# Rotary halves crossed by ScalarE instead of swap transfers, and the probability exchange split into parts issued from two engines

### Which function is being tuned?

```python
def _rotate_half(x):
    x1, x2 = jnp.split(x, 2, axis=-1)
    return jnp.concatenate((-x2, x1), axis=-1)
...
q = (h @ wq + bq).reshape(b, s, H, HD).transpose(0, 2, 1, 3)
k = (h @ wk + bk).reshape(b, s, H, HD).transpose(0, 2, 1, 3)
v = (h @ wv + bv).reshape(b, s, H, HD).transpose(0, 2, 1, 3)
...
q = q * cos + _rotate_half(q) * sin
k = k * cos + _rotate_half(k) * sin
scores = jnp.einsum('bhqd,bhkd->bhqk', q, k) / math.sqrt(HD)
scores = jnp.where(causal[None, None], scores, jnp.finfo(jnp.float32).min)
probs = jax.nn.softmax(scores.astype(jnp.float32), axis=-1).astype(q.dtype)
out = jnp.einsum('bhqk,bhkd->bhqd', probs, v)
out = out.transpose(0, 2, 1, 3).reshape(b, s, H * HD)
return out @ wo + bo
```

### What was edited?

The bias activation writes its bank in two instructions of 64 partitions each, the upper half of the bank into the lower half of the buffer and the other way round, so that the swapped copy is there without a DMA; the buffer has four slots instead of two of each kind, and all swaps go. The exchange of the first half is issued by ScalarE, in `head` between the high part of bank 0 and the exponent of tile 5. That of the second half stays with SyncE and is issued in two parts: the blocks of key tiles 0 to 3, then those of 4 to 7, of which `near_outputs` alone waits for the latter. The order inside `head` changes on TensorE, ScalarE and VectorE. Left out of the diff below: the removal of the swaps from SyncE's start and end.

```diff
--- before.py
+++ after.py
@@ -170,7 +170,7 @@
         nothing = prob_b[:, 0, 0:P]
         out_st = prob_b[:, :, :].rearrange("p a (t d) -> p (a t) d", d=D)
         work = sb("work", [P, 7, CH])
-        qb, qs, qc = work[:, 0:2, :], work[:, 2:4, :], work[:, 4:7, :]
+        qs, qc = work[:, 0:4, :], work[:, 4:7, :]
         gelu = work[:, 0:2, :]
         be2 = work[:, 4:6, :].rearrange("p a (e n) -> p (a e) n", n=D)
         attn_st = work[:, 0:4, :]
@@ -291,8 +291,7 @@
         qk_mm = event("qk_mm", all4)
         first_hi = event("first_hi", all4[:8])
         first_lo = event("first_lo", all4[:8])
-        qb_done = event("qb_done", heads4)
-        swapped = [event(f"swapped_{s}", [(u, x) for u, x in heads4 if x % 2 == s], 32) for s in range(2)]
+        crossed = event("crossed", heads4)
         sin_done = event("sin_done", heads4)
         cos_done = event("cos_done", heads4)
         rope_done = event("rope_done", heads4)
@@ -307,7 +306,7 @@
         pT_cleared = sem("pT_cleared")
         t_copied = event("t_copied", t_groups)
         turn_done = event("turn_done", [(u, i) for u in TURNED for i in range(NT)])
-        exchanged = [event(f"exchanged_{c}", [(u,) for u in TURNED], 4 * 16) for c in range(NC)]
+        exchanged = [event(f"exchanged_{part}", [(u,) for u in TURNED], 4 * 16) for part in range(3)]
         first_mm = event("first_mm", first4)
         pv_mm = event("pv_mm", outs2)
         o_hi = event("o_hi", outs2)
@@ -436,9 +435,6 @@
             n = shared[use]
             return ps_m[:, n, :] if n < 2 else ps_t[:, n - 2, :]
 
-        def swap_of(u, x):
-            return swapped[x % 2]
-
         def ring3(u, x):
             return (4 * (u - 2) + x) % 3
 
@@ -696,6 +692,7 @@
 
             def near_outputs(u):
                 pe.wait_ge(v_copied.sem, v_copied.at(values_of(u), 3))
+                pe.wait_ge(exchanged[2].sem, exchanged[2].at(u))
                 for j in range(TC, NT):
                     last = block_product(u, 1, j, j == NT - 1)
                 last.then_inc(pv_mm.sem, pv_mm.up(u, 1))
@@ -909,28 +906,29 @@
                 n = u + 1
                 v_next = values_of(u) + 1
                 project_q(n, 0)
+                project_q(n, 1)
                 scores(u, 4)
-                scores(u, 5)
-                project_q(n, 1)
                 if by_blocks(u - 1):
                     far_outputs(u - 1, 0)
-                scores(u, 6)
-                project_q(n, 2)
-                scores(u, 7)
+                scores(u, 5)
                 if by_blocks(u - 1):
                     far_outputs(u - 1, 1)
+                scores(u, 6)
+                if by_blocks(u - 1):
                     near_outputs(u - 1)
+                scores(u, 7)
+                project_v(v_next, 2 * half_of(u))
+                out_project(u - 1, 1, 0)
+                scores(n, 0)
+                project_q(n, 2)
+                scores(n, 1)
+                out_project(u - 1, 1, 1)
                 project_q(n, 3)
                 early_outputs(u)
-                out_project(u - 1, 1, 0)
-                scores(n, 0)
-                out_project(u - 1, 1, 1)
-                scores(n, 1)
-                project_v(v_next, 2 * half_of(u))
+                project_v(v_next, 2 * half_of(u) + 1)
                 scores(n, 2)
+                scores(n, 3)
                 out_project(u, 0, 0)
-                scores(n, 3)
-                project_v(v_next, 2 * half_of(u) + 1)
                 out_project(u, 0, 1)
 
 
@@ -1211,11 +1209,21 @@
                 if u == 2 and x == 0:
                     act.wait_ge(bqk_done, 1)
                 act.wait_ge(qk_mm.sem, qk_mm.at(u, x))
-                before = q_before(u, x, 2)
+                before = q_before(u, x, 4)
                 if before:
-                    act.wait_ge(swap_of(*before).sem, swap_of(*before).at(*before))
-                act.activation(qb[:, x % 2, :], m_bank("q", u, x), ACT.Identity,
-                               bias=bqk[:, j, head_:head_ + 1]).then_inc(qb_done.sem, qb_done.up(u, x))
+                    act.wait_ge(rope_done.sem, rope_done.at(*before))
+                half, bank = HD // 2, m_bank("q", u, x)
+                act.activation(qs[0:half, x, :], bank[half:HD], ACT.Identity, bias=bqk[half:HD, j, head_:head_ + 1])
+                act.activation(qs[half:HD, x, :], bank[0:half], ACT.Identity,
+                               bias=bqk[0:half, j, head_:head_ + 1]).then_inc(crossed.sem, crossed.up(u, x))
+
+            def exchange_early(u):
+                act.wait_ge(turn_done.sem, turn_done.at(u, TC - 1))
+                act.wait_ge(pv_mm.sem, pv_mm.at(u - 1, 0))
+                source, to = (x.rearrange("p (g n) -> p g n", g=4) for x in (turned[0], moved[0]))
+                for g in range(4):
+                    act.dma_start(to[:, g, :], source[g * Q4:(g + 1) * Q4, :, :]).then_inc(exchanged[0].sem, 16)
+                exchanged[0].up(u)
 
             def high_qk(u, x):
                 j, c = QK_JC[x]
@@ -1449,30 +1457,31 @@
                 if r == 3:
                     high_qk_weights(p + 1, 1)
                 add_bias(n, 0)
+                add_bias(n, 1)
                 exponent(u, 4)
-                add_bias(n, 1)
+                high_qk(n, 0)
+                exchange_early(u)
                 exponent(u, 5)
-                exponent(u, 6)
-                add_bias(n, 2)
-                exponent(u, 7)
-                high_qk(n, 0)
+                high_qk(n, 1)
                 if by_blocks(u - 1):
                     high_o(u - 1, 1)
-                high_qk(n, 1)
+                exponent(u, 6)
+                copy_values(v_next, 2 * half_of(u))
+                exponent(u, 7)
+                add_bias(n, 2)
+                exponent(n, 0)
                 add_bias(n, 3)
-                high_o(u, 0)
-                exponent(n, 0)
                 if r == 0:
                     high_o_weights(p, 1)
                 if r == 3:
                     high_o_weights(p + 1, 0)
+                high_o(u, 0)
+                exponent(n, 1)
                 high_qk(n, 2)
-                copy_values(v_next, 2 * half_of(u))
-                exponent(n, 1)
+                copy_values(v_next, 2 * half_of(u) + 1)
                 exponent(n, 2)
                 high_qk(n, 3)
                 exponent(n, 3)
-                copy_values(v_next, 2 * half_of(u) + 1)
 
 
             def ends():
@@ -1802,7 +1811,7 @@
                 head_ = 2 * pair_of(u) + h
                 if u == 2 and x == 0:
                     dve.wait_ge(rope_ld, 32)
-                dve.wait_ge(qb_done.sem, qb_done.at(u, x))
+                dve.wait_ge(crossed.sem, crossed.at(u, x))
                 before = q_before(u, x, 3)
                 if before:
                     dve.wait_ge(qk_lo_done.sem, qk_lo_done.at(*before))
@@ -1851,7 +1860,8 @@
                 elif (u, i) == (TURNED[0], TC):
                     dve.wait_ge(pv_mm.sem, pv_mm.at(u - 1, 1))
                 elif i % TC == 0:
-                    dve.wait_ge(exchanged[c].sem, exchanged[c].at(u - 1))
+                    for part in ((0,), (1, 2))[c]:
+                        dve.wait_ge(exchanged[part].sem, exchanged[part].at(u - 1))
                 to = turned[c].rearrange("p (g j i q) -> p j i g q", g=4, i=TC, q=Q4)[:, 0:i + 1, i % TC, :, :]
                 blocks = probs(i).rearrange("p (j g k) -> p j g k", g=4, k=Q4)
                 dve.transpose(out=to, in_=blocks).then_inc(turn_done.sem, turn_done.up(u, i))
@@ -2069,47 +2079,47 @@
                     turn_probs(u, 1)
                     turn_probs(u, 2)
                     turn_probs(u, 3)
+                rotate(n, 0)
                 row_max(u, 4)
-                rotate(n, 0)
+                rotate(n, 1)
                 invert(u, 0)
                 row_max(u, 5)
                 if r == 2:
                     low_qk_weights(p + 1, 0)
                 if r == 3:
                     low_qk_weights(p + 1, 1)
-                rotate(n, 1)
                 turn_probs(u, 4)
                 row_max(u, 6)
                 turn_probs(u, 5)
-                row_max(u, 7)
-                rotate(n, 2)
-                turn_probs(u, 6)
-                turn_probs(u, 7)
                 if by_blocks(u - 1):
                     low_o(u - 1, 1)
+                row_max(u, 7)
+                turn_probs(u, 6)
+                row_max(n, 0)
+                accumulate(u - 1, 1, 0)
+                turn_probs(u, 7)
+                rotate(n, 2)
+                accumulate(u - 1, 1, 1)
+                row_max(n, 1)
                 rotate(n, 3)
-                accumulate(u - 1, 1, 0)
-                row_max(n, 0)
-                invert(u, 1)
-                row_max(n, 1)
                 low_o(u, 0)
                 if by_blocks(n):
                     turn_probs(n, 0)
-                accumulate(u - 1, 1, 1)
                 row_max(n, 2)
+                row_max(n, 3)
```

(64 more changed lines are left out.)

### What did one profiled run look like?

The page is one execution under the profiler, slowest core; times in us unless marked ns, Lnnn a source line. Parts: engine busy times, 40 slices in busy tenths (PEclk is TensorE's granted clock), DMA queues, the critical chain, the costliest instruction groups (busy, mean ns, idle before and its releaser), DMA issues.

```text
span 1184.8 us, 17045 instructions
## 1 busy us (share of the span) xinstructions
PE 1081.6 (91%) x5636; PEld 869.5 (73%) x5636; DVE 756.2 (64%) x1725; ACT 711.2 (60%) x1248; POOL 634.1 (54%) x516
## 2 busy tenths in 40 slices
PE   9999979989889998998899989898898997999997
PEld 8998867767667766776676767666676676878897
DVE  7544467666666766666676667665666663655786
ACT  5556856555555655565555656555556553687766
POOL 2226755555545554555455545554455453785766
PEclk9999989999999999999999999998999998999999
DMA  4001367676667766776676667666776774221102
GB/s 166 1 7 52 121 122 163 141 163 136 137 144 163 150 145 142 165 152 143 144 169 143 148 139 168 141 141 135 161 147 138 155 149 99 48 68 62 36 1 72
DMA packets 65527, 144.42 MB, mean 122 GB/s; under 512 B 9376, under 2 KB 13600, under 8 KB 65440
## 3 DMA queue, kind: packets, MB, share of 16 engines
q1 hardware_dynamic: 65296, 143.30, 54.1%
q10 hardware_dynamic: 144, 0.03, 0.0%
HBM read 17.47 MB, written 4.19 MB: 18 GB/s over the span
## 4 chain that ended last, share of the span: by engine, by line
PE 45%; DMA 19%; SPq 12%; issue 11%; POOL 8%; ACT 4%; DVE 0%; POOLq 0%; ACTq 0%; DVEq 0%
DMA we<-pT 18%; PE ps_m L493 13%; PE ps_t L680 12%; PE ps_s L493 12%; SPq L2583 9%; POOL work L2314 2%; POOL work L2318 2%; PE ps_m L656 2%; PE ps_m L672 2%; POOL qk_lo L2325 2%; PE ps_t L643 2%; ACT work L1217 1%; SPq L2575 1%; SPq L2574 1%; PE ps_m L680 1%
## 5 line engine op out<-in xcount | busy, mean ns | idle before, releaser
L2314 POOL TENSOR_TENSOR work<-work,rope 128x512 f32<-128x512 f32 x128 | 164.7, 1287 | 373.8 <-DMA work<-work 352.1
L1266 ACT ACTIVATE prob_b<-ps_s,nmax 128x640 f32<-128x640 f32 (+3 forms) x136 | 219.5, 1614 | 221.4 <-DVE nmax L1842 221.1
L1842 DVE CUSTOM_DVE_ANT_0 ps_s<-ps_s,causal 128x128 f32<-128x128 f32 (+7 forms) x272 | 206.5, 760 | 171.4 <-PE ps_s L493 167.8
L680 PE MATMUL ps_t<-we,values 128*128 128x512 f32 (+3 forms) x432 | 186.1, 578 | 80.3 <-DMA we<-pT 80.3
L680 PEld LDWEIGHTS ps_t<-we,values 128*128 128x128 f32 x432 | 84.8, 202 | 159.9 <-issue 149.2
L2325 POOL TENSOR_TENSOR qk_lo<-work,qk_hi 128x512 fp32r<-128x512 f32 x128 | 164.6, 1300 | 36.9 <-ACT qk_hi L1223 36.7
L2318 POOL TENSOR_TENSOR work<-work 128x512 f32<-128x512 f32 x128 | 165.2, 1290 | 10.0
L493 PE MATMUL ps_s<-qk_hi 128*128 128x384 f32 (+5 forms) x384 | 153.6, 400 | 6.0 <-POOL qk_lo L2325 5.4
L1857 DVE STREAM_TRANSPOSE pT<-prob_b 128x640 f32<-128x640 f32 (+1 forms) x112 | 116.6, 1041 | 54.1 <-DMA we<-pT 37.0
L493 PE MATMUL ps_s<-qk_lo,qk_hi 128*128 128x384 f32 (+5 forms) x384 | 135.0, 351 | 0.0
L493 PE MATMUL ps_s<-qk_hi,qk_lo 128*128 128x384 f32 (+5 forms) x384 | 133.8, 348 | 0.0
(11 more groups left out here) (244 smaller groups left out, 2620.6 us busy)
## 6 DMA issues: line engine op xcount, KB each, us to landing
we<-pT SPq DMA_DIRECT2D x112, 512.0 KB, 8.8
work<-work SPq DMA_DIRECT2D x256, 128.0 KB, 2.4
early_pT<-shared_ln SPq DMA_DIRECT2D x112, 256.0 KB, 5.5
wst<-in_head_qk SPq DMA_DIRECT2D x16, 256.0 KB, 3.4
acc<-in_x_tiles SPq DMA_DIRECT2D x8, 256.0 KB, 8.0
wo_st<-in_L_ffn_wo SPq DMA_DIRECT2D x16, 128.0 KB, 3.8
wst<-in_pair_v SPq DMA_DIRECT2D x8, 256.0 KB, 4.5
x_rows<-acc SPq DMA_DIRECT2D x4, 512.0 KB, 3.6
```

The source lines that it names most:

```text
L680: return pe.matmul(out, values[:, s, j, h * HD:(h + 1) * HD], probs_, start=j == 0, stop=last)
L1266: act.activation(to, scores_, ACT.Exp, bias=nmax[:, u % 2, i:i + 1], scale=-1.0, accum_out=rsum[:, u % 2, i:i + 1]).then_inc(exp_done.sem, ...
L1842: dve.tensor_tensor_reduce(s, s, causal[:, T - (i + 1) * P:T], -1.0, ABOVE_ALL, ALU.add, ALU.min, accum_out=nmax[:, u % 2, i:i + 1]).then_ ...
L2314: pool.tensor_tensor(qs[:, x % 2, :], qs[:, x % 2, :], sin_t[:, c * CH:(c + 1) * CH], ALU.mult).then_inc(sin_done.sem, sin_done.up(u, x))
```

### What were the times without the change?

| | |
|---|---|
| median of 3 runs | 1187.75 us (1182.06 to 1193.07) |
| profiled execution | 1186.58 us, span 1184.8 us, granted TensorE clock 0.963 |
| busy: TensorE, VectorE, ScalarE, GpSimd | 1081.6 us (91%), 756.2 us (64%), 711.2 us (60%), 634.1 us (54%) |
| DMA traffic | 144.42 MB, mean 122 GB/s |

### What did the forecast say?

TensorE was taken as the bound, losing mostly 87 us of exchange waits. Less 1 to 2 us a unit given back for ScalarE, the net was 42 to 84 us, likeliest about 60: 1128 us, range 1085 to 1185.

### Faster or slower?

New time over old: 0.9117, so faster.

The changed kernel takes 1082.26 us (median of 4 runs, 1081.16 to 1082.38) against 1186.06 us for the kernel before (median of 4 runs): ratio 0.9117, 95% interval 0.9072 to 0.9162, some 104 us less.

What follows compares the result with a forecast made beforehand.

Steps and rivals of the forecast that it cites:

- the split: Second half's exchange, split by key tiles: the first PV products wait for half the bytes only; no separate gain given.
- the wait and its cause: TensorE's PV products wait 87 us for the second half's exchange, queued behind the fourth bank's swap; nearly all should go.
- the swap in front of the exchange: SyncE's queue: with the fourth bank's swap gone, the second half's exchange can start about 3 us sooner.
- the data come 5 us or more sooner: Second half's exchange: earlier start and split bring its data to TensorE 5 us or more ahead of before.
- The step that failed: TensorE's waits in the repeated head stage: nearly all of 87 us expected to go, with no clock term.
- ScalarE's price: ScalarE's extra activations and exchange issues in each unit delay tile 5's exponent and tile 7's scores: 1 to 2 us given back.
- the net of 42 to 84 us: Whole gain over 28 units of the head stage, at 1.5 to 3 us a unit; about 60 us likeliest.
- The second bias activation of each bank: ScalarE, each bank: two activations of about 0.69 us instead of one, some 2.8 us a unit.

### Why was the prediction wrong?

The prediction was 1128 us, with a range of 1085 to 1185 us; measured were 1082.26 us.

**Main cause of the outcome.** TensorE waited for the second half's probability exchange, 87.1 us in 28 units, because SyncE, which issues in program order, had the rotary swap of the fourth bank in front of it. The last transpose of the half was done 3.0 us on average (84 us in all) before the exchange could start. With the swaps gone the start follows 0.03 us behind the transpose. The kernel before with that one thing changed, ScalarE writing the halves crossed, took 1078.44 us: all of the gain, without the split, the new order or the second queue. Its wait for the exchange is 8.8 us, and its exchange takes about as long as before (7.79 us for four issues against 7.66, 8.7 us from issue to landing against 8.8).

**Right: the wait and its cause.** The prediction read the 87 us as the bound, named the swap in front of the exchange as 3 us of delay, and expected nearly all of the wait to go. After the change 2.1 us are left. Its estimate that the data come 5 us or more sooner holds too: the first of them had landed 17.9 us after the last transpose before, and 8.0 us after it now.

**Not needed in the old order: the split.** The prediction also counted on PV products (the products of probabilities and values) that wait for half the bytes. With the exchange unsplit and the old order of work nine tenths of the wait were gone as well. The split and the new order together are worth about 16 us: 1078.44 us without them, 1062.33 us with them, both with the first half's exchange on SyncE. The new order uses the split: TensorE comes for the data 10.8 us after the last transpose, by an estimate some 4 us before an unsplit exchange would have landed (14.5 us with the swaps out).

**The step that failed: the clock was left out of the sum.** The prediction took a wait to cost its own length. It costs more. Behind 21 of the 28 waits the PV matmuls ran at up to 1194 ns instead of 592, so at 1.2 instead of 2.4 GHz, and the scores after them were slow too; the four products of one unit took 3.34 us after a 2.84 us wait, at a granted clock of 0.56, where 1.88 us is usual. When the waits went, the granted clock rose from 0.963 to 0.994 and TensorE's busy time for the same work fell from 1081.6 to 1048.3 us, 33 us that no term of the sum held. The clock accounts for it by an estimate: a mean of 0.963 over 1184.8 us is some 88 us at the lower clock, 0.994 over 1080.4 us some 13 us, and the 75 us between lose half, 37 us. Filling part of the wait with 2.6 us of throw-away matmuls a unit made the kernel before 25 us faster (1160.74 us, ratio 0.9785), with the products still starting as their data landed. This is what the Trainium skill describes on its page "TensorE: Matmul & The Clock Gate", section "HAM oscillation — how this bites in real kernels": in the kernel that it tells of, waits for a DMA between bursts of matmuls make each next burst start cold, that is, at the lower clock. The trace here agrees for 21 of the 28 waits, at up to 1194 against 592 ns; behind the other 7 the products ran at the usual pace.

**The other mis-sized term: ScalarE's price.** 1 to 2 us a unit, 28 to 56 us, were given back for it. (Taken from the 87 us of waiting, that is a gain of 31 to 59 us; the net of 42 to 84 us was set higher than its own terms give. With the 33 us of the clock put in they give 64 to 92 us, still less than 104.) Moving the first half's issues from ScalarE to SyncE brings the kernel after from 1082.26 to 1062.33 us, so they cost 20 us, 0.7 us a unit. The mechanism was the forecast one: the issues hold ScalarE for some 4 us, the exponent of tile 5 starts some 3.5 us late, and TensorE waits for it. But it waits less than forecast: 4.1 us once at the start of the stage, 1.1 to 1.2 us in every fourth unit, and some 0.3 us at most in the others. The second bias activation of each bank, also counted, cost nothing that can be measured: with it alone in the kernel, TensorE waits 1.1 us in all for exponents.

**The sum as it should have been:** 85 us of waits for the exchange gone, 33 us of faster matmuls, 15 us of new waits for the exponent: 103 us, against 104 measured. The new waits reach into the 33 us as well: with the issues back on SyncE the waits fall by 13.6 us and the busy time by another 7.5 us, which makes the 20 us. At least part of the 7.5 us is the clock again, which was 0.50 in the 3 us behind the wait of 4.1 us; in the rest of the stage it stayed at 1.00.

**On the second queue.** The Trainium skill ("Perfetto Trace Analysis", section "DMA Optimizations") says that balancing DMAs over the engines that can issue them may help where the generation of descriptors, which keeps the issuing engine busy, is the bottleneck. The exchange's issues on SyncE looked like that before, 9% of the span in the chain of work that ended last. Here the second engine took 20 us away from the gain, because it was not free: ScalarE has 803 us of work in 1080. One queue held both halves once the swaps were out of it.

### What carries over to other kernels?

Where an engine waits for a transfer, compare the end of the work that feeds the transfer with the moment of its issue; what stands between them in the issuing engine's program can be moved or removed, and that gap times its count is a first estimate of the waiting that can go (here 84 of 87 us). Where the waiting engine is TensorE, add what the matmuls behind the wait lose to the lower clock: read their longest duration against their median. Before an issue is put on a compute engine, ask which of its next results another engine needs.

### What did the runs show of the hardware?

- Behind 21 of TensorE's 28 waits for the exchange the trace shows it at the lower clock (PV matmuls of up to 1194 ns), and behind 7 at the full one: a wait of 2.84 us had slow products behind it, one of 2.71 us in the unit before had not. With filler matmuls in the waits the products behind them ran at the full clock in all 27 units of the repeated stage; in a unit that still waited 0.77 us, four took 1.98 us, close to the usual 1.88.
- An activation that reads 64 partitions and writes the other 64 takes as long as one on all 128: 685 ns on average against 688. Two of them replaced two transfers that landed 2.3 us after their issue.
- A 128 KB transfer issued from ScalarE's queue 1.8 us behind the start of the exchange landed after 12.8 us, and its issue took 3.6 us; issued ahead of the exchange on SyncE's queue it landed after 2.3 us. The second queue gave it no way around the exchange.
